# A graph network's first layer: one-hots built by broadcast compares, records stored in three parts, and four products per two units

## What was changed

Per unit, three broadcast `tensor_tensor` operations on VectorE replace twelve `tensor_scalar` operations; the weighted half of `cell_hot` is now the plain half times the weight. TensorE takes four products of the first layer after every second unit (the even ones from the third on) instead of two after every unit. ScalarE copies the weights into the records before it issues its loads, the records are stored in parts of 32, 48 and 48 partitions, and the first batch is gathered when the first part is stored. The loads of the edge arrays move from ScalarE's queue at the start to SyncE's queue behind the dense stores of groups 1 to 6. The transposition of the GCN weight and its copy move into the second group, and VectorE no longer waits for the weights before the first unit.

```diff
-            for first in (0, 64):
-                sp.dma_start(rec_d[first * per:(first + 64) * per, :].rearrange("(p i) n -> p i n", i=per),
+            for first, count, done in ((0, 32, "records_begun"), (32, 48, "scratch_out"), (80, 48, "scratch_out")):
+                sp.dma_start(rec_d[first * per:(first + count) * per, :].rearrange("(p i) n -> p i n", i=per),
...
-            load_span(sp, t65_h, A["edge_type_65"], "edges_in")
             load_samples(2)
             load_samples(3)
...
+            edge_tiles = [(dst_i, A["dst"]), (src_i, A["src"]), (edge_w, A["edge_weight"]),
+                          (t65_i, A["edge_type_65"]), (t8_i, A["edge_type_8"])]
+            sp.wait_ge(sem("pool_made"), 12)
             for g in range(NDG):
...
+                if g == 1:
+                    load_span(sp, t65_h, A["edge_type_65"], "edges_in")
+                if 2 <= g < 2 + len(edge_tiles):
+                    load_edges(sp, *edge_tiles[g - 2], "edges_in")
...
+            pool.wait_ge(sem("records_begun"), 16)
+            gather_records(0)
             pool.wait_ge(sem("scratch_out"), 48)
-            for c in range(NBATCH):
+            for c in range(1, NBATCH):
                 gather_records(c)
...
         def _(act):
+            act.sem_inc(sem("act_hot_done"), 1)
+            act.wait_ge(sem("halo_in"), 128)
+            act.activation(rec_e[:, :, 2 * ROW:3 * ROW], w_h[:, HALO:WIDE].rearrange("p (i e) -> p i e", e=ROW),
+                           ACT.Copy).then_inc(sem("w_taken"), 1)
             for tile, weight in small:
...
-            act.wait_ge(sem("pool_made"), 12)
-            load_edges(act, dst_i, A["dst"], "edges_in")
-            load_edges(act, src_i, A["src"], "edges_in")
-            for tile, name in ((edge_w, "edge_weight"), (t65_i, "edge_type_65"), (t8_i, "edge_type_8")):
-                load_edges(act, tile, A[name], "edges_in")
-            act.sem_inc(sem("act_hot_done"), 1)
-            act.wait_ge(sem("halo_in"), 128)
-            act.activation(rec_e[:, :, 2 * ROW:3 * ROW], w_h[:, HALO:WIDE].rearrange("p (i e) -> p i e", e=ROW),
-                           ACT.Copy).then_inc(sem("w_taken"), 1)
...
-            act.wait_ge(sem("gcn_w_turned"), 1)
-            act.activation(gcn_wt[:, :], post_ps[0:D, 0:D], ACT.Copy).then_inc(sem("gcn_wt_done"), 1)
-            act.wait_ge(sem("weights_in"), WEIGHTS)
...
                     build(u)
-                    if g >= 1 and i >= 2:
-                        agg(g - 1, 2 * (i - 2), min(NB, 2 * (i - 1)))
+                    if g >= 1 and i >= 2 and i % 2 == 0:
+                        agg(g - 1, 4 * (i // 2 - 1), min(NB, 4 * (i // 2)))
...
-            agg(NDG - 2, 2 * (units_of(NDG - 1) - 2), NB)
+            agg(NDG - 2, 4, NB)
...
-                for t in range(min(UNIT_TILES, TILES - UNIT_TILES * u)):
-                    n = UNIT_TILES * u + t
-                    cell = fields[:, 1, n:n + 1]
-                    dve.tensor_scalar(src_hot[:, u % 2, t, :], iota_r[:, :], fields[:, 0, n:n + 1], None,
-                                      ALU.is_equal)
-                    dve.tensor_scalar(cell_hot[:, u % 2, t, 0:NQ], iota_q[:, :], cell, None, ALU.is_equal)
-                    last = dve.tensor_scalar(cell_hot[:, u % 2, t, NQ:2 * NQ], iota_q[:, :], cell,
-                                             fields[:, 2, n:n + 1], ALU.is_equal, ALU.mult)
-                last.then_inc(sem("cells"), 1)
+                n = min(UNIT_TILES, TILES - UNIT_TILES * u)
+                first = UNIT_TILES * u
+
+                def each(k, width):
+                    return fields[:, k, first:first + n].unsqueeze(2).to_broadcast([128, n, width])
+
+                plain = cell_hot[:, u % 2, 0:n, 0:NQ]
+                dve.tensor_tensor(plain, iota_q[:, :].unsqueeze(1).to_broadcast([128, n, NQ]), each(1, NQ),
+                                  ALU.is_equal).then_inc(sem("plain_cells"), 1)
+                dve.tensor_tensor(src_hot[:, u % 2, 0:n, :], iota_r[:, :].unsqueeze(1).to_broadcast([128, n, 128]),
+                                  each(0, 128), ALU.is_equal)
+                dve.wait_ge(sem("plain_cells"), u + 1)
+                dve.tensor_tensor(cell_hot[:, u % 2, 0:n, NQ:2 * NQ], plain, each(2, NQ), ALU.mult)\
+                   .then_inc(sem("cells"), 1)
...
             dve.wait_ge(sem("x_fm_done"), XBANKS)
-            dve.wait_ge(sem("weights_in"), WEIGHTS)
```

More of the change, by code:

```diff
@@ L530, in _ @@
             per = SPAN // ROW
-            for first in (0, 64):
-                sp.dma_start(rec_d[first * per:(first + 64) * per, :].rearrange("(p i) n -> p i n", i=per),
+            for first, count, done in ((0, 32, "records_begun"), (32, 48, "scratch_out"), (80, 48, "scratch_out")):
+                sp.dma_start(rec_d[first * per:(first + count) * per, :].rearrange("(p i) n -> p i n", i=per),
                              bass.AP(tensor=rec_e[:, :, :].tensor, offset=first * RECROWS * 3 * ROW,
-                                     ap=[[RECROWS * 3 * ROW, 64], [3 * ROW, per], [1, 3 * SLOT]]))\
-                  .then_inc(sem("scratch_out"), 16)
-            load_span(sp, t65_h, A["edge_type_65"], "edges_in")
+                                     ap=[[RECROWS * 3 * ROW, count], [3 * ROW, per], [1, 3 * SLOT]]))\
+                  .then_inc(sem(done), 16)
             load_samples(2)
@@ L880, in _ @@
                     evict(u)
+                    if i == 3 and g == 1:
+                        act.wait_ge(sem("gcn_w_turned"), 1)
+                        act.activation(gcn_wt[:, :], post_ps[0:D, 0:D], ACT.Copy)\
+                           .then_inc(sem("gcn_wt_done"), 1)
                     if i == 3 and g >= 2:
@@ L1206, in _ @@
             turn_x(0, False)
-            pe.wait_ge(sem("weights_in"), WEIGHTS)
-            pe.transpose(post_ps[0:D, 0:D], gcn_w[:, :], ident[0:D, 0:D]).then_inc(sem("gcn_w_turned"), 1)
             def turn_fields(c):
@@ L1290, in turn_pair @@
                 last.then_inc(sem("pair_z_turned"), 1)
-            pe.wait_ge(sem("gcn_wt_done"), 1)
             turn_fields(0)
@@ L1297, in _ @@
                     build(u)
-                    if g >= 1 and i >= 2:
-                        agg(g - 1, 2 * (i - 2), min(NB, 2 * (i - 1)))
+                    if g >= 1 and i >= 2 and i % 2 == 0:
+                        agg(g - 1, 4 * (i // 2 - 1), min(NB, 4 * (i // 2)))
+                    if g == 1 and i == 2:
+                        pe.wait_ge(sem("weights_in"), WEIGHTS)
+                        pe.transpose(post_ps[0:D, 0:D], gcn_w[:, :], ident[0:D, 0:D])\
+                          .then_inc(sem("gcn_w_turned"), 1)
+                    if g == 2 and i == 2:
+                        pe.wait_ge(sem("gcn_wt_done"), 1)
                     if g >= 2 and i == 2:
@@ L1798, in learn @@
                 if g == 0:
+                    dve.wait_ge(sem("records_begun"), 16)
                     dve.wait_ge(sem("scratch_out"), 48)
```

## The computation

```python
def gin_layer(x, src, dst, ew, w1, b1, w2, b2):
    msg = x[src] * ew[:, None]
    agg = jax.ops.segment_sum(msg, dst, num_segments=x.shape[0])
    h = agg + x
    h = jax.nn.relu(h @ w1 + b1)
    return h @ w2 + b2
...
h = gin_layer(h, ...)          # three of them, relu between
x = _layernorm(x + h)
# then: relational layers over 65 edge types, a GCN layer, a relational layer over 8 edge types
```

## Baseline

| what | value |
|---|---|
| time, median of 3 runs | 2810.65 us (2808.41 to 2822.08) |
| profiled execution | 2819.33 us, span 2817.4 us |
| busy over the span | PE 68%, DVE 55%, POOL 43%, ACT 19% |
| granted TensorE clock over the span | 0.787 |
| stretch 70 to 140 us | PE busy 52.53 us, DVE 66.93 us, granted clock 1.00 |
| stretch 300 to 500 us | PE busy 176.46 us, DVE 177.75 us, granted clock 0.69 |
| stretch 700 to 900 us | PE busy 181.59 us, DVE 100.10 us, granted clock 0.92 |
| `src_hot` compare, 128x128 | 782 times, mean 278 ns |
| plain `cell_hot` compare, 128x50 | 782 times, mean 241 ns |
| weighted `cell_hot` compare, 128x50 | 782 times, mean 302 ns |
| one count of samples, three passes of 1.81 us | 5.5 us |

### Profiler output for the unedited kernel

One profiled execution on the slowest core, in us unless ns is written; L12 is line 12 of the kernel. 1 busy time (PEld: TensorE's weight loads), 2 busy tenths in 40 slices (PEclk: granted clock), 3 DMA queues, 4 the chain that ended last, 5 costly groups with the idle time before them and its releaser, 6 DMA issues.

```text
span 2817.4 us, 34323 instructions
## 1 busy us (share of the span) xinstructions
PE 1902.1 (68%) x10480; PEld 1207.0 (43%) x10480; DVE 1545.1 (55%) x5510; ACT 548.2 (19%) x1672; POOL 1203.8 (43%) x1287
## 2 busy tenths in 40 slices
PE   0787899776898965777777555555557855555554
PEld 0655566544555533444444333333335523333332
DVE  1999988957625554555556345555453324333342
ACT  0334434432213322212121100000001200000000
POOL 1000000000000017777777477777770057777775
PEclk9968766888899986989889767767678956676666
DMA  7223313259796982444444411111113511111111
GB/s 168 86 86 142 146 71 144 118 231 363 307 385 216 307 253 54 120 139 124 135 128 132 150 27 26 27 26 26 26 26 121 194 36 28 28 28 27 28 27 22
DMA packets 128381, 333.09 MB, mean 118 GB/s; under 512 B 75577, under 2 KB 82849, under 8 KB 108078
## 3 DMA queue, kind: packets, MB, share of 16 engines
q1 hardware_dynamic: 67728, 287.66, 28.6%
q0 software_dynamic: 40608, 42.35, 7.6%
q10 hardware_dynamic: 19921, 1.54, 0.5%
HBM read 154.83 MB, written 176.62 MB: 118 GB/s over the span
## 4 chain that ended last, share of the span: by engine, by line
POOL 40%; PE 18%; DVE 16%; issue 16%; DMA 6%; ACTq 1%; SPq 1%; ACT 1%; POOLq 0%; DVEq 0%
POOL msgs L748 40%; PE sum_ps L1252 6%; DVE cell_hot L1714 4%; DVE src_hot L1711 4%; PE tab_ps L1231 4%; DVE cell_hot L1713 3%; DMA table_t65a<-table_two 2%; DMA dense_w<-dense_w_d 2%; PE tab_ps L1359 1%; DMA records_d<-rec_e 1%; PE sum_ps L1598 1%; PE sum_ps L1359 1%; PE tab_ps L1574 1%; SPq L611 1%; DVE under_mark L1663 1%
## 5 line engine op out<-in xcount | busy, mean ns | idle before, releaser
L1422 PE MATMUL sum_ps<-hot,msgs 128*64 128x200 f32 x2496 | 725.9, 457 | 510.0 <-DMA msgs<-table_t,rows_now 214.4
L1422 PEld LDWEIGHTS sum_ps<-hot,msgs 128*64 128x64 f32 x2496 | 432.7, 185 | 750.0 <-DMA msgs<-table_t,rows_now 227.4
L748 POOL DMA_INDIRECT msgs<-table_t65a,rows_now x416 | 400.4, 963 | 730.2 <-DMA table_t65a<-table_blk 603.7
L748 POOL DMA_INDIRECT msgs<-table_t,rows_now x416 | 392.8, 944 | 285.0 <-DMA table_t<-table_blk 158.5
L748 POOL DMA_INDIRECT msgs<-table_t65b,rows_now x416 | 392.7, 944 | 157.7 <-issue 126.2
L1231 PE MATMUL tab_ps<-cell_hot,src_hot 64*128 64x100 f32 x2348 | 307.8, 356 | 90.9 <-DVE cell_hot L1714 90.8
L1231 PEld LDWEIGHTS tab_ps<-cell_hot,src_hot 64*128 64x128 f32 x2348 | 267.6, 255 | 177.5 <-DVE cell_hot L1714 148.4
L1971 DVE TENSOR_SCALAR hot<-aux_ps,rel_now,w_now 128x200 f32<-128x200 f32 x832 | 339.9, 474 | 2.8
L1714 DVE TENSOR_SCALAR cell_hot<-iota_q,fields 128x50 f32<-128x50 f32 x782 | 236.4, 302 | 0.0
L1711 DVE TENSOR_SCALAR src_hot<-iota_r,fields 128x128 f32<-128x128 f32 x782 | 217.7, 278 | 25.0 <-PE aux_ps L1231 15.4
L1985 DVE TENSOR_TENSOR acc<-acc,sum_ps 64x200 f32 (+1 forms) x78 | 27.5, 353 | 347.4 <-PE sum_ps L1422 341.5
(11 more groups left out here) (236 smaller groups left out, 2451.1 us busy)
## 6 DMA issues: line engine op xcount, KB each, us to landing
dense_w<-dense_w_d SPq DMA_DIRECT2D x24, 3200.0 KB, 12.7
dense_w_d<-dense_w SPq DMA_DIRECT2D x12, 3200.0 KB, 9.3
table_t65b<-table_blk SPq DMA_DIRECT2D x25, 924.0 KB
table_t65b<-table_blk SPq DMA_DIRECT2D x25, 896.0 KB
dense_c_d<-dense_c SPq DMA_DIRECT2D x12, 1600.0 KB, 14.2
cnt_in<-dense_c_d SPq DMA_DIRECT2D x12, 1600.0 KB, 7.3
table_t65a<-table_blk SPq DMA_DIRECT2D x13, 924.0 KB
table_t65a<-table_blk SPq DMA_DIRECT2D x13, 896.0 KB
```

The source lines that it names most:

```text
L748: pool.indirect_dma_start(out=msgs[:, u, j, :], out_offset=None, in_=table[:, :], in_offset=bass.IndirectOffsetOnAxis(ap=rows_now[:, u, j: ...
L1422: last = pe.matmul(sum_ps[u][0:D, 0:WIN], msgs[:, u, j, :], hot[:, u, j, :], start=(j == 0), stop=(j == TILE - 1))
```

## Timing with the edit

Faster: a run takes 7.0% less time than it did.

The changed kernel takes 2621.96 us (median of 4 runs, 2616.80 to 2629.34) against 2816.36 us before: ratio 0.9304, 95% interval 0.9250 to 0.9357. The profiled executions have spans of 2615.0 and 2817.4 us, so the traces differ by 202.4 us.

The account below looks back on a forecast made before the run. The prediction took VectorE to bound the first layer before the change and TensorE after it, with the clock deciding the size. Gains of 156 us (stage) and 35 us (start) sum to 190 us, giving 2621 us; predicted 2622 us, range 2565 to 2690.

Parts of the forecast that it names:

- The main cause: First layer: VectorE's twelve compares set the 2.27 us unit period; three operations take about 1.2 us, below TensorE's 1.55 us.
- The start: Before the first unit: first fields arrive by about 36 us instead of 71.77 us, gaining 35 us whole.
- The stage: First layer: 385 us against 541 us, with 0.7 of the time at full clock and about 25 us for counts and group boundaries.
- The grouping: First layer: four products at a time instead of two change only the number of switches, worth a few us.
- The dense stores: The moved edge loads could delay these stores, but they have a whole group's time to land; no size given.
- The case of a TensorE at 1.2 GHz through the whole stage: First layer: 608 us plus stalls, 90 us more than now, kernel near 2865 us; chance of slower 0.03.

## Looking back

### Why the prediction was right in its sum and wrong in three of its terms

**The main cause holds.** The forecast was that VectorE's twelve small compares set the pace of the first layer, and that three broadcast operations make TensorE the limit. Two kernels that differ in the compares alone, with the early start and two layer products per unit in both, took 2797.12 and 2655.58 us; the stage shrank from 532 to 372.5 us. So the broadcast is worth about 142 us, of some 196 us for the whole change (a ratio of 0.9304, on a time before of 2820 us); put alone into the kernel before it gained 132 us. At the full clock the unit's period fell from 2.27 us to 1.65 us with two products per unit and to 1.49 us with four. VectorE's work per unit, forecast at 1.2 us, measured 1.15 us from unit to unit without a wait, and TensorE's 1.49 us against a forecast of 1.55 us.

**The start was mis-sized.** The forecast put the first fields at 36 us and the gain at 35 us. The first compare came at 52.9 us and the gain was 19.5 us in the traces, 23 us in the runs with the changed loads, stores and order alone. The step that failed is that only the records were thought to hold the first unit: they were in use at 35.2 us, but ScalarE went on issuing 31 weight and bias loads until 46.2 us, ahead of its copies of the turned x and the fields. With these loads on SyncE's queue the first compare came at 33.1 us, though the kernel's time (2609.03 us, ratio 0.9244) was not clearly lower. The edge loads, which the change does move away, were only the last of what stood in that queue, and six bias loads took 17.26 us to issue beside the record stores, after 3.82 us before.

**The stage was mis-sized the other way.** The forecast was 385 us against 541 us, a gain of 156 us, with TensorE at the full clock for 0.7 of the time. Measured were 363 us and a gain of 179 us: the granted clock of the stage was 0.95, so TensorE ran at 2.4 GHz for some 0.9 of it. At the full clock alone the period gives 196 x 0.78 us = 153 us; the other 26 us are a remainder, in which what the clock gave and what the counts and group starts cost are not separated, and no run changed the clock by itself. What TensorE did before the clock fell can be read in the timeline of the kernel before, around the start of a group, where no layer products stand between the units:

```profile
330.88 0.35 PE L1231 MATMUL tab_ps<-cell_hot,src_hot 64*128 64x100 f32 x1 [0.55 <-DVE cell_hot L1714]
...
333.47 1.14 PE L1231 MATMUL tab_ps<-cell_hot,src_hot 64*128 64x100 f32 x16 [1.46 <-DVE cell_hot L1714]
335.74 0.53 PE L1231 MATMUL tab_ps<-cell_hot,src_hot 64*128 64x100 f32 x1 [1.13 <-DVE cell_hot L1714]
338.01 2.03 PE L1231 MATMUL tab_ps<-cell_hot,src_hot 64*128 64x100 f32 x16 [0.24 <-DVE cell_hot L1714]
339.97 1.12 PE L1252 MATMUL sum_ps<-dense_w,x_nm 125*64 125x256 f32 x4
```

After waits of 1.46 and 1.13 us for VectorE the first product takes 0.53 us instead of 0.35 us, and the next sixteen 2.03 us instead of 1.14 us: the lower level. In the kernel after, around the start of its last group, the waits are 0.55 and 0.29 us, and the products stay at 1.14 us:

```profile
397.64 1.51 PE L1233 MATMUL tab_ps<-cell_hot,src_hot 64*128 64x100 f32 x17 [0.55 <-DVE cell_hot L1727]
...
400.22 1.14 PE L1233 MATMUL tab_ps<-cell_hot,src_hot 64*128 64x100 f32 x16 [0.29 <-DVE cell_hot L1727]
401.29 1.08 PE L1254 MATMUL sum_ps<-dense_w,x_nm 125*64 125x256 f32 x8
```

The Trainium skill, "TensorE: Matmul & The Clock Gate", Part 1, says of the clock that "the default state is throttled, and activity releases the throttle"; the fall behind the waits agrees with it. So does the start of the stage in the kernel before: sixteen products take 2.03 us while TensorE waits for VectorE unit after unit, and the full clock comes at 133.59 us, after TensorE has had layer products between the units, and no wait, from 125.77 us on.

**The grouping was taken too lightly.** It was put at a few us. Taking it out of the changed kernel cost 1.2%, some 34 us (17 to 52) by the two kernels' ratios to the kernel before, and 22 us in the stage of the traces, where the granted clock was 0.92 instead of 0.95; by itself, in the kernel before, it gained 12 us. Each return from layer products of 125 rows to the one-hots' halves of 64 rows left TensorE's weight loads idle for 0.39 us, and four products together halve the number of these returns: a pair of units takes 2.97 us instead of 3.31 us, so a change to the layer's products and back costs 0.34 us.

**What did not happen.** The dense stores were not held up in a way that shows: from the first layer's end on, the traces differ by 3.8 us. The case of a TensorE at 1.2 GHz through the whole stage, with a kernel at 2865 us, did not come about, since the clock went the other way.

The start fell short by about 16 us and the stage, clock and grouping together, went beyond by about 23 us; the predicted 2622 us met the measured 2621.96 us because these two errors nearly cancel. That it met it to a tenth of a microsecond is luck: the four runs lie between 2616.80 and 2629.34 us, and the forecast started from a time before of 2810.65 us where the later median is 2816.36 us.

### What to carry to other kernels

Before a limit is taken from one engine, work out the next engine's period at both clock levels; with its waits gone its clock can rise as well, as it did here, from 0.78 at most to 0.95 of full speed over the stage, and one more 0.28 us operation per unit on the freed engine took some 36 us back. Check the granted clock against the duration of a known product: the column read 1.00 where sixteen products took 2.03 us instead of 1.14 us. When several things lie ahead of a first result, list all that its consumer waits for, the issuing queues of the engines in between among them: moving the records forward only exposed 31 loads on ScalarE's queue. Put matmuls that use the array in the same shape next to each other once TensorE is the limit; the same regrouping gained 12 us while VectorE was the limit and some 34 us (17 to 52) when it no longer was.

### What the runs showed of the hardware

- A change from matmuls on 125 rows to pairs on 64 rows left TensorE's weight loads idle for 0.39 us each time, and a change there and back cost 0.34 us of a pair of units; the forecast had taken these switches for nearly free.
- Six bias loads on ScalarE's queue took 3.82 us to issue in the kernel before and 17.26 us beside the record stores, 2.9 us each, and held ScalarE for that time. The DMA engines' share was 0.42 and 0.97 there; that this is the cause is likely, but not shown.
- The clock went with VectorE's load: with one more compare per unit the granted clock of the stage was 0.89 instead of 0.95, and 0.53 instead of 0.81 in its first 46 us, in the one trace taken of each.
- The stage of the kernel before began at the lower clock level and stayed there for 60 us: every one-hot product up to 132 us took 0.42 to 0.53 us, against 0.27 to 0.35 us later, while the column of the granted clock read 1.00.
